# A mixture-of-experts layer with memory attention: setup and attention rearranged into a pipeline of steps

### What does this kernel compute?

```python
mod = (silu(c) @ wmod).reshape(32, 6, 1, 128)
sa, ca, ga, sb, cb, gb = mod[:, 0], ..., mod[:, 5]
ga, gb = sign(ga) * maximum(|ga|, 0.25), sign(gb) * maximum(|gb|, 0.25)
h = layernorm(x) * (1 + ca) + sa
# attention with a memory M (32 x 32), over time t, shared by the 32 sequences
q, k, v = h @ Wq.T, h @ Wk.T, h @ Wv.T
for t in range(256):
    r[t] = q[t] @ M.T
    M = 0.99 * M + v[t].T @ k[t] / 32
x = x + ga * (r @ Wo.T) * sigmoid(gate)
h = layernorm(x) * (1 + cb) + sb
# 8 experts, each token is sent to the best 2
p = softmax(h @ Wg + bg); the two largest, rescaled to sum 1
x = x + gb * sum over the two of p_e * (gelu(h @ W1[e] + b1[e]) @ W2[e] + b2[e])
```

### What was edited?

- The loads are ordered by first use: the condition and the constants on ScalarE's queue; on the other queue group 0 of x, then the modulation weights, the small weights, x of groups 1 and 2, all four parts of the expert weights, the rest of x. Each small set has a semaphore of its own. The expert weights go straight to their place and not by way of `stage`.
- One step w of the loop takes the first norm of group w+2 (LEAD), the attention of w, the residual sum and the second norm of w-1 and the routing of w-2; there are 18 steps where there were 19 rounds.
- The mask of the scores (a factor per row, for rows of earlier time steps) is put on by three ScalarE activations in place of a VectorE product with a mask matrix; scores that the mask leaves out are in part not computed.
- The shift of the first modulation (`sa`) is no longer added by VectorE but on TensorE: three bf16 matmuls (high, middle and low part) add it to the transposed group in PSUM. The bias of the logits and the base of the ranks are added on TensorE also.
- VectorE no longer casts the chosen indices, nor adds bias and base, nor keeps the running count in float32: the counts stand as a fifth column of T.
- The copy of the destinations into the rows moves from GpSimd to ScalarE.
- The split of the expert weights moves from the first rounds of the loop to its end: 16 copies on ScalarE and 16 subtractions on VectorE (they were 4 and 4, the subtractions on GpSimd).

```diff
-XB = 4
+LEAD = 2
+LAG = 3
...
-    before = ti[:, None] < ti[None, :]
-
-    mask = np.where(before, DECAY ** (-1.0 - ti[:, None]) / NB, 0.0).astype(np.float32)
-    mask = np.broadcast_to(mask, (P, P))
+    mscale = (DECAY ** (-1.0 - ti) / NB).astype(np.float32)[:, None]
...
+        identb = sb("identb", [P, P], BF16)
+        shift = sb("shift", [P, 3, D], BF16)
...
+            load_x(0)
+            sp.dma_start(wmS, wmod).then_inc(S["wmod_in"], 16)
+            for dst, src in first:
+                sp.dma_start(dst, src).then_inc(S["first_in"], 16)
+            load_x(1)
+            for dst, src in rest:
+                sp.dma_start(dst, src).then_inc(S["consts_in"], 16)
+            load_x(2)
+            load_w1(0)
+            load_w1(1)
+            load_w2(0)
+            load_w2(1)
+            for n in range(3, 6):
+                load_x(n)
+            sp.wait_ge(S["products"], 2)
+            for n in range(6, NG):
+                load_x(n)
...
+            pool.memset(aS[:].rearrange("p c t -> p (c t)"), 0.0).then_inc(S["cleared"], 1)
...
-            def split_w1(i):
-
-                pool.wait_ge(S["split_hi"], i + 1)
-                part = W1hl[:, i * NE // 2:(i + 1) * NE // 2]
-                pool.tensor_tensor(part[:, :, 1], stage[:, i, :].rearrange("p (e f) -> p e f", f=DFF),
-                                   part[:, :, 0].bitcast(F32), ALU.subtract).then_inc(S["split_lo"], 1)
-
...
-            split_w1(0)
-            split_w1(1)
+
+            pool.wait_ge(S["zeroed"], 3)
             for n in range(NG):
-                at_least(pool, rows_out[n % RB], rows_sent(n % RB, n))
-                for k in range(2):
-                    ins = pool.tensor_copy(rows[:, n % RB, k, :, D:D + 1].bitcast(I32).rearrange("p c a -> p (c a)"),
-                                           dest[:, k, n * BC:(n + 1) * BC])
-                ins.then_inc(S["dest_set"], 1)
                 pool.wait_ge(S["pos_ready"], n + 1)
-                pool.wait_ge(S["dest_set"], n + 1)
                 pool.wait_ge(S["h2_ready"], n + 1)
                 pool.wait_ge(S["h2_copied"], n + 1)
...
-                if n < 2:
-                    split_w2(n)
...
+            def masked(g):
+
+                act.wait_ge(S["s_ps"], g + 1)
+                at_least(act, S["o_ps"], g)
+                for t in range(1, TI):
+                    ins = act.activation(aS[0:t * NB, :, t * NB:(t + 1) * NB],
+                                         bank[4][0:t * NB, :].rearrange("p (c t) -> p c t", c=BC)[:, :, t * NB:(t + 1) * NB],
+                                         ACT.Copy, scale=mscale[0:t * NB, :])
+                ins.then_inc(S["a_ready"], 1)
...
+            def second_rows(p):
+
+                act.wait_ge(S["h2_ready"], p + 1)
+                if p == 0:
+                    act.wait_ge(S["consts_in"], 16 * len(rest))
+                act.activation(rows[:, p % RB, 1, :, 0:D], rows[:, p % RB, 0, :, 0:D], ACT.Copy)
+                act.activation(rows[:, p % RB, :, :, D:D + 1].bitcast(I32).rearrange("p k c a -> p k (c a)"),
+                               dest[:, :, p * BC:(p + 1) * BC], ACT.Copy).then_inc(S["h2_copied"], 1)
...
+                for e in range(i * NE // 2, (i + 1) * NE // 2):
+                    act.activation(W1hl[:, e, 0], W1hl[:, e, 1].bitcast(F32), ACT.Copy).then_inc(S["split_hi"], 1)
 
             def split_w2(i):
                 act.wait_ge(S[f"w2_in{i}"], 16)
-                act.activation(W2hl[:, i * NE * FB // 2:(i + 1) * NE * FB // 2, 0:D],
-                               stage[:, i, :].rearrange("p (e d) -> p e d", d=D), ACT.Copy).then_inc(
-                                   S["split_hi"], 1)
+                for e in range(i * NE // 2, (i + 1) * NE // 2):
+                    part = W2hl[:, e * FB:(e + 1) * FB]
+                    act.activation(part[:, :, 0:D], part[:, :, D:].bitcast(F32), ACT.Copy).then_inc(S["split_hi"], 1)
 
             norm_roots(0)
-            for n in range(NG + 2):
-                steps(n)
-                if n in (2, 3):
-                    split_w1(n - 2)
-                elif n in (4, 5):
-                    split_w2(n - 4)
-
+            first_norm(0)
+            transposed(0)
+            norm_roots(1)
+            for w in range(NG + 2):
+                f, m, l = w + LEAD, w - 1, w - 2
+                if has(w) and w > 0:
+                    transposed(w)
+                if has(l):
+                    transposed2(l)
+                if has(w):
+                    queries_keys(w)
+                if has(l):
+                    second_rows(l)
+                if normed(f):
+                    norm_roots(f)
+                if has(w):
+                    values(w)
+                    if w == 0:
+                        act.wait_ge(S["cleared"], 1)
+                    masked(w)
+                if has(m):
+                    second_norm(m)
+                if w == 0:
+                    first_norm(1)
+                if has(f):
+                    first_norm(f)
+
+            for i in range(2):
+                split_w1(i)
+            for i in range(2):
+                split_w2(i)
...
+            def scaled_input(n):
+
+                z = hn[:, n % 2]
+                dve.wait_ge(S["z1"], n + 1)
+                dve.tensor_tensor(z, z, per_token(1), ALU.mult).then_inc(S["h_ready"], 1)
...
+            def ranked(l):
+
+                dve.wait_ge(S["rk_ps"], l + 1)
+                return mark(dve.tensor_tensor(
+                    rk2[:].rearrange("p k c e -> p k (c e)"),
+                    bank[6][:, P:P + BC * NE].rearrange("p (a w) -> p a w", a=1).broadcast_to((P, 2, BC * NE)),
+                    oh[:].rearrange("p k c e -> p k (c e)"), ALU.mult))
+
+            def placed(l, k):
+                after(k)
+                at_least(dve, rows_out[l % RB], rows_sent(l % RB, l))
+                with nc.allow_low_precision(reason="one row number and zeros: exact"):
+                    dve.tensor_reduce(pos[:, l % RB, :], rk2[:].rearrange("p k c e -> p (k c) e"), AX_X,
+                                      ALU.add).then_inc(S["pos_ready"], 1)
...
-            for n in range(NG + 3):
-                if has(n - 2):
-                    residual(n - 2)
-                if n > 0 and normed(n):
-                    statistics(n)
-                    roots(n)
-                choice_and_states(n - 3, n - 1)
-                modulation_and_places(n, n - 2, n - 3)
+            for w in range(NG + 2):
+                f, m, l = w + LEAD, w - 1, w - 2
+                if has(w) and w > 0:
+                    transposed(w)
+                if has(l):
+                    transposed2(l)
+                if has(w):
+                    queries_keys(w)
+                if has(l):
+                    second_rows(l)
+                if normed(f):
+                    norm_roots(f)
+                if has(w):
+                    values(w)
+                    if w == 0:
+                        act.wait_ge(S["cleared"], 1)
+                    masked(w)
+                if has(m):
+                    second_norm(m)
+                if w == 0:
+                    first_norm(1)
+                if has(f):
+                    first_norm(f)
+
+            for i in range(2):
+                split_w1(i)
+            for i in range(2):
+                split_w2(i)
...
+            def scaled_input(n):
+
+                z = hn[:, n % 2]
+                dve.wait_ge(S["z1"], n + 1)
+                dve.tensor_tensor(z, z, per_token(1), ALU.mult).then_inc(S["h_ready"], 1)
...
+            def ranked(l):
+
+                dve.wait_ge(S["rk_ps"], l + 1)
+                return mark(dve.tensor_tensor(
+                    rk2[:].rearrange("p k c e -> p k (c e)"),
+                    bank[6][:, P:P + BC * NE].rearrange("p (a w) -> p a w", a=1).broadcast_to((P, 2, BC * NE)),
+                    oh[:].rearrange("p k c e -> p k (c e)"), ALU.mult))
+
+            def placed(l, k):
+                after(k)
+                at_least(dve, rows_out[l % RB], rows_sent(l % RB, l))
+                with nc.allow_low_precision(reason="one row number and zeros: exact"):
+                    dve.tensor_reduce(pos[:, l % RB, :], rk2[:].rearrange("p k c e -> p (k c) e"), AX_X,
+                                      ALU.add).then_inc(S["pos_ready"], 1)
...
-            for n in range(NG + 3):
-                if has(n - 2):
-                    residual(n - 2)
-                if n > 0 and normed(n):
-                    statistics(n)
-                    roots(n)
-                choice_and_states(n - 3, n - 1)
-                modulation_and_places(n, n - 2, n - 3)
+            then(dve.tensor_scalar(mod[:, 2, :], mod[:, 2, :], gateS[:], None, ALU.mult))
+            dve.wait_ge(S["consts_in"], 16 * len(rest))
+            mark(dve.tensor_scalar(baseb[:], expert_base, 1.0 / P, None, ALU.mult))
```

(205 more changed lines are left out.)

448 lines of the change are left out of this document (177 added, 271 removed).

### Where does the old version spend its time?

How to read it: one execution, slowest core, us unless ns; L and a number is a source line. 1 busy time by engine, 2 the same in 40 slices (tenths; PEclk the granted TensorE clock), 3 DMA queues, 4 the chain that set the end, 5 groups by cost and what they waited for, 6 DMA issues and landing times.

```text
span 575.7 us, 11437 instructions
## 1 busy us (share of the span) xinstructions
PE 438.9 (76%) x3079; PEld 376.7 (65%) x3079; DVE 449.3 (78%) x1443; ACT 379.6 (66%) x879; POOL 324.7 (56%) x329
## 2 busy tenths in 40 slices
PE   3586696689898998840199999999999999995000
PEld 1355464556666566630099999999999999995000
DVE  3688777878777869563179999999999999993395
ACT  3345643454656645331079999999999999995472
POOL 0003367677777675666306656565565665887275
PEclk9998776796979878775589999999999999999555
DMA  7301241022222111114212322323223222220799
GB/s 189 107 20 49 62 129 46 26 69 66 78 66 76 49 47 35 42 39 123 66 43 68 88 76 80 86 79 81 82 67 83 74 80 78 66 80 28 257 355 264
DMA packets 56170, 50.38 MB, mean 88 GB/s; under 512 B 8442, under 2 KB 45606, under 8 KB 56113
## 3 DMA queue, kind: packets, MB, share of 16 engines
q1 hardware_dynamic: 45280, 31.84, 20.3%
q0 software_dynamic: 8640, 17.06, 8.8%
q10 hardware_dynamic: 2192, 0.81, 0.6%
HBM read 27.22 MB, written 23.37 MB: 88 GB/s over the span
## 4 chain that ended last, share of the span: by engine, by line
ACT 22%; issue 12%; PE 9%; DVE 3%; DMA 3%; POOL 3%; POOLq 0%; DVEq 0%; ACTq 0%; SPq 0%
ACT stage L527 15%; ACT att L538 4%; PE bank L1028 2%; ACT hn L545 2%; DVE bank L847 2%; POOL routed L405 2%; PE bank L1032 1%; DMA stage<-y_rows 1%; POOL y_rows L416 1%; PE kv L1015 1%; DMA rows<-y_rows 1%; PE kv L1017 1%; PE kv L1016 1%; DVE vS L852 1%; PE bank L1003 1%
## 5 line engine op out<-in xcount | busy, mean ns | idle before, releaser
L416 POOL DMA_INDIRECT y_rows<-hn,rows x142 | 149.7, 1054 | 104.7 <-ACT hn L545 80.6
L405 POOL DMA_INDIRECT routed<-rows,pos x128 | 128.9, 1007 | 57.3 <-issue 42.6
L816 DVE TENSOR_TENSOR gl<-stage,gh 128x1024 fp32r<-128x1024 f32 x71 | 86.5, 1218 | 4.4 <-ACT gh L532 4.3
L1028 PE MATMUL bank<-gh,W2s 128*128 128x256 f32 x568 | 79.8, 282 | 1.2 <-ACT hn L545 1.2
L532 ACT ACTIVATE gh<-stage 128x1024 fp32r<-128x1024 f32 x71 | 75.3, 1061 | 2.3
L1028 PEld LDWEIGHTS bank<-gh,W2s 128*128 128x128 f32 x568 | 73.1, 188 | 1.5 <-issue 1.4
L527 ACT ACTIVATE stage<-kv,bs 128x256 f32<-128x256 f32 x144 | 56.6, 475 | 25.7 <-PE kv L1017 25.2
L464 ACT ACTIVATE hT<-bank 128x512 f32<-128x512 f32 x16 | 9.6, 597 | 81.9 <-PE bank L878 81.9
L809 DVE CAST W2s<-W2hl 128x1024 fp32r x71 | 49.2, 693 | 10.1 <-PE bank L1032 1.2
L527 ACT ACTIVATE stage<-bank,bs 128x256 f32<-128x256 f32 x140 | 54.9, 475 | 0.9 <-PE bank L1017 0.3
L826 DVE CAST W1s<-W1hl 128x1024 fp32r x71 | 48.5, 683 | 0.6 <-issue 0.6
(11 more groups left out here) (169 smaller groups left out, 1127.0 us busy)
## 6 DMA issues: line engine op xcount, KB each, us to landing
rows<-routed SPq DMA_DIRECT2D x71, 132.0 KB, 2.2
X<-in_L_attn_x SPq DMA_DIRECT2D x64, 64.0 KB
rows<-y_rows SPq DMA_DIRECT2D x8, 512.0 KB, 7.3
stage<-y_rows SPq DMA_DIRECT2D x8, 512.0 KB, 7.1
out<-X SPq DMA_DIRECT2D x12, 256.0 KB, 6.8
y_rows<-hn,rows POOLq DMA_INDIRECT x142
stage<-in_L_ffn_W SPq DMA_DIRECT2D x2, 1024.0 KB, 6.9
routed<-rows,pos POOLq DMA_INDIRECT x128, 2.3
```

What stands on the lines that cost most here:

```text
L405: pool.indirect_dma_start(routed, bass.IndirectOffsetOnAxis(pos[:, n % RB, k * BC + j:k * BC + j + 1], 0), rows[:, n % RB, k, j, :], None) ...
L416: pool.indirect_dma_start(y_rows, bass.IndirectOffsetOnAxis(tin[:, j.place, h, D:D + 1].bitcast(I32), 0), ysb[:, j.place % YSLOTS, h, :], ...
L816: dve.tensor_tensor(gl[:, b, :], g[:, b, :], gh[:, b, :].bitcast(F32), ALU.subtract).then_inc(S["gl_ready"], 1)
L1028: pe.matmul(y, W2s[:, b, f, i * D:(i + 1) * D], gh[:, b, f * TR:(f + 1) * TR], start=(f == 0 and i == 0), stop=False)
```

### How fast was the old version?

| | us |
|---|---|
| time, median of 3 runs | 577.97 (574.83 to 578.25) |
| time of the profiled execution | 577.53 |
| its span in the trace | 575.7 |
| TensorE busy | 438.9 (76%) |
| VectorE busy | 449.3 (78%) |
| ScalarE busy | 379.6 (66%) |
| GpSimd busy | 324.7 (56%) |

### Faster or slower?

The kernel now needs 9.7% less time.

| | time, us (median of 4) | ratio to before, 95% interval |
|---|---|---|
| before | 576.40 (574.70 to 578.25) | 1 |
| after | 520.76 (518.12 to 522.14) | 0.903 (0.898 to 0.908) |

The kernel became 55.6 us faster. The profiled execution took 522.14 us, its span 519.9 us.

The account below looks back on a forecast made before the run. The prediction took GpSimd's list as the first stage's limit: last landing 50 + 15 x 11.2 + 10.6 + 2.4 = 231 us in place of 281, less 2 us for the split, so 530 us from 578; it predicted 528 us, range 510 to 548.

Parts of the forecast that it names:

- GpSimd's list sets the end, from its first scatter it has almost no pause.: First stage before the change: GpSimd's own work in program order sets its end, almost unbroken from 73.05 us, 12.1 us per group.
- The first scatter at about 50 us.: GpSimd's first scatter comes forward from 73.05 us to about 50 us, by routing two groups behind and shorter setup.
- GpSimd's 10.6 us per group, raised to 11.2 us per step because of TensorE.: Attention loop after the change: GpSimd needs some 10.6 us per group; 11.2 us per step taken, TensorE the closest rival limit.
- The last landing at 231 us, and 2 us for the split behind the loop.: End of first stage: last scatter lands at 231 us in place of 281; weight split behind VectorE's last step charged 2 us.
- VectorE's savings alone are worth nothing.: Attention loop: less work on VectorE gains nothing by itself, because GpSimd's list sets the end.
- Removing the subtractions gives back 18 us of GpSimd's time.: Weight split: taking all four subtractions off GpSimd frees 18 us there, with the waits around them.

### Why was the prediction right, and where its reason was wrong?

The forecast was 528 us (510 to 548); 520.8 us came out.

**Main cause.** In the kernel before, the rounds of the attention loop set the end of the first stage, by the positions (row numbers in `routed`) that VectorE writes and GpSimd needs for its scatters. From the first to the 14th group they came 14.5 us apart ((245.9 - 56.9) / 13), and after the change 9.7 us apart, less than the 10.83 us that GpSimd's own list takes per group. With all of GpSimd's relief but the old loop (split behind the loop, copies of the destinations on ScalarE), the kernel took 548.3 us and GpSimd waited for the positions of 14 groups; with the new loop 520.8 us. Of the 56 us, taken in this order, some 29 us belong to the split and the copies, and some 27 us to the new loop with its shorter setup (3.8 us of them to the first scatter, which starts that much earlier). With the copies back on GpSimd the new kernel took 535.5 us, with the split back 537.2 us: now GpSimd sets the end.

- **"GpSimd's list sets the end, from its first scatter it has almost no pause."** This step was wrong for the kernel before. It was read from the fifth group, where GpSimd still had a backlog from the subtractions ahead of it: that group's positions stood at 127.67 us and its scatters began at 133.64. From 180 us on it waits for positions in six groups, up to 4.75 us for one. On that list alone the kernel with split and copies taken off GpSimd should have taken 525 us; it took 548.3. That the forecast held all the same is in part luck: the change also brought the rounds from 14.5 to 9.7 us, which the prediction gave no reason for, and only so the list is in fact what ends last.
- **The first scatter at about 50 us.** Right: 50.95.
- **GpSimd's 10.6 us per group, raised to 11.2 us per step because of TensorE.** The list was nearly right (10.83 measured), the raise was not: a step takes 9.68 us. TensorE is indeed the fullest engine of the loop (38.79 of 40 us). But its 10.6 busy us per group were its busy share of 120 to 160 us times GpSimd's 12.1 us, while the rounds there took 13.4 us ((166.17 - 112.72) / 4), so it was busy for 11.8 us of each, at a clock of 0.87. That the rounds were longer than GpSimd's groups was there to be seen. At the full clock the work is shorter: 9.83 us in the one round between 112 and 246 us that ran at 0.96 (154.4 to 166.2 us), and 9.45 us of each step after the change, where the granted clock was 1.00. This is the term that was too large: 11.2 in place of GpSimd's 10.83 us, over 15 groups, is 5.6 us, and the landing that was foretold is 5.4 us too late.
- **The last landing at 231 us, and 2 us for the split behind the loop.** 225.57 us, and the split stood wholly beside the scatters: VectorE's last subtraction ends at 210.7 us, 15 us before the last landing. The sum of the prediction gave 530 us, and it forecast 528 without saying why; 520.8 lies 9 us below the sum, 5.4 by the landing, 2 by the split and 1.6 because the kernel before took 576.4 us and not 578.
- **"VectorE's savings alone are worth nothing."** True in the old order, and for another reason than the one given (GpSimd's list). With the mask on ScalarE and the shift on TensorE, but the old order of the rounds and GpSimd already relieved, the kernel went from 548.3 to 562.2 us: VectorE had less work and waited longer, from 120 to 180 us 9.5 us for ScalarE in place of 4.7, and 6.4 us for TensorE in place of 5.0. In the new order the same two moves are worth 9.0 us (529.7 with them undone), by way of the clock: with them undone six steps ran at 0.63 to 0.86 and took 16 us more than at 1.00. In the new order the next groups' norms are done two steps ahead. ScalarE's wait for the transposed group, with mask and shift on VectorE in both, was 20.8 us for 6 groups in the old order and 1.3 us for 6 in the new (100 to 170 us).
- **Removing the subtractions gives back 18 us of GpSimd's time.** In the new kernel they cost 16.4 us. In the old one they cost the loop: VectorE's cast of the indices took 3.7 to 4.0 us beside them, TensorE paused 4.6 to 4.9 us and went on at half the clock, and the three rounds between the first positions and the fourth, in which three of the four fell, took 18.3 to 18.9 us.

What stays open: the 18.5 us between 548.3 us (old order) and 529.7 us (new order, mask and shift on VectorE in both) contain the order, the early setup and some six small VectorE operations that the change also drops; they were not run apart. The traces show only that the first positions come 6.8 us earlier (46.91 and 53.71 us) and that the 13 steps behind them are 0.84 us shorter each. Nor was it tried why one scatter in each step takes 1.6 us. The one at 118.77 us runs beside three VectorE operations with two SBUF inputs each (118.29 to 120.29 us), and the one of 1.12 us at 121.97 beside another (from 121.58 us); but of the scatters beside the subtractions of the split, which have two SBUF inputs too, one took 1.50 us and the others 0.95 to 0.98.

### What carries over to other kernels?

When two engines feed each other, look at the waits of the later one over the whole stage, also near its end, before calling its list the limit: a backlog at the start hides that the producer is slower. Whether taking work off a busy engine helps can depend on the order: here the same two moves cost 14 us in the old order and gave 9 us in the new. And a busy share is turned into time per round with the length of that engine's own round; TensorE's, taken at a lower clock, must not be carried over to a loop that runs at the full one.

### What did the runs show of the hardware?

- VectorE and GpSimd can shut each other out. A VectorE cast of 32 elements per partition took 3.70 to 3.98 us beside GpSimd's subtraction of 4.50 us, and 0.16 to 0.22 us otherwise; it ended at 90.21 us, GpSimd at 90.17 us. In the new kernel, which has no cast but a product that reads two SBUF tiles, with the split put back that product took 4.53 and 2.81 us in place of 0.23 us, each until GpSimd's subtraction was done. The other way round, a subtraction that started at 41.67 us, behind a VectorE sum of two SBUF tiles (41.63 us, 0.67 us), took 5.01 us in place of 4.50. VectorE's searches (0.15 us) and its update of the state, with one input from PSUM (0.26 us), went on beside a subtraction at their usual lengths, from 85.77 to 86.51 us of the kernel before. The Trainium skill says in "SBUF — State Buffer", section "Who interferes with whom", that the two contend: a VectorE instruction with two SBUF inputs contends with a GpSimd instruction that reads SBUF, and copies and casts can contend by their faster mode. These runs agree for both forms, though that the cast ran in its faster mode no run shows.
- TensorE lost its clock in a loop with pauses and kept it in one without. In the kernel before it was granted 1.00 from 83 to 86 us, waited 4.61 us for T, and was granted 0.50 from 91 to 100 us; eight matmuls took 2.06 us there and 1.14 us at the full clock. From 57 to 113 us the clock was 0.71 on average, so part of that stretch ran at the lower level, 1.2 GHz. It fell without a long wait also: from 126 to 141 us no wait of TensorE was longer than 0.5 us, and the clock went from 1.00 to 0.50. In the kernel after it was 1.00 from 40 to 160 us, with TensorE busy for 116.5 of these 120 us and one filling matmul per step, where the kernel before had four per round. What length or number of pauses decides was not tried.
